# Single-head attention stages: plain fp32 products on 64 partitions, one batch on each half

## The edit

In both single-head attention stages, the transposed input of a pair now has batch 0's 64 features on partitions 0 to 63 and batch 1's on partitions 64 to 127, 256 columns wide in place of 512. Two transposes replace four. Q, K, scores and V are each one plain fp32 product per batch with a contraction of 64 partitions, taken from the unsplit weights, which stand on both halves of the partitions. Q and K of the two batches go to the two halves of the PSUM partitions; the scores of the two batches go to two banks, in the order query block, then batch; V and the output of the two batches go to two banks. All low parts, and VectorE's three instructions that made them, are gone, and GpSimd writes the transpose's input once, not twice. On TensorE the transposes of the input now stand ahead of the Q and K products.

```diff
--- before.py
+++ after.py
@@ -167,13 +167,13 @@
                              prm, cst, x_feat, x_tok, weights, small, consts, vmem,
                              x_in, w0_in, w_in, t_in, ctx, xh, xl, W)
         shared = (st6, mv, ve, rstd, xc, xd, xh, xl)
-        counts = phase_small_attention(nc, Scope(nc), sem, "l1", psum, T, shared, W, ident, neg_half, False,
+        counts = phase_small_attention(nc, Scope(nc), sem, "l1", psum, T, shared, w_raw, ident, neg_half, False,
                               zero1[:, 0:1], zero1[:, 0:1], None, prm("gamma"), float(L1_D) ** -0.5)
         phase_l2_attention(nc, Scope(nc), sem, psum, T, shared, W, ident, neg_half, zero1, prm("wo"))
         ffn_buffers = ffn_alloc(sb)
         counts2 = phase_ffn(nc, sem, "f2", psum, T, shared, W, prm, ident, cst, sel, neg_half, euler, ffn_buffers, None,
                            out_done)
-        phase_small_attention(nc, Scope(nc), sem, "l3", psum, T, shared, W, ident, neg_half, True,
+        phase_small_attention(nc, Scope(nc), sem, "l3", psum, T, shared, w_raw, ident, neg_half, True,
                               prm("bq"), prm("bk"), prm("bv"), None, float(D3) ** -0.5, counts)
         phase_ffn(nc, sem, "f3", psum, T, shared, W, prm, ident, cst, sel, neg_half, euler, ffn_buffers, out, out_done, counts2)
 
@@ -604,14 +604,14 @@
     last.then_inc(s_xd, 1)
 
-def phase_small_attention(nc, sb, sem, tag, psum, T, shared, W, ident, neg_half, normed, bq, bk, bv, gain, scale, counts=None):
+def phase_small_attention(nc, sb, sem, tag, psum, T, shared, w_raw, ident, neg_half, normed, bq, bk, bv, gain, scale, counts=None):
 
     bank = [psum[:, i, :] for i in range(8)]
     st6, mv, ve, rstd, xc, xd, xh, xl = shared
-    names = "stats aggr var rstd cent xd xt hi lo qk v qkhi qklo vc s max nm exp rz rg pt ptc o t"
+    names = "stats aggr var rstd cent xd xt xc qk v qkc vc s max nm exp rz rg pt ptc o t"
     s_ = counts if counts else {n: sem(f"sa_{n}") for n in names.split()}
     PAIRS = B // 2
     U = 2 * TB
@@ -623,9 +623,10 @@
         if not (isinstance(value, int) and value <= 0):
             eng.wait_ge(s_[name], value + before * per_step.get(name, 1))
 
-    qh = [sb(f"{tag}_qh{p}", [P, 2 * N], F32R) for p in range(2)]
-    kh = [sb(f"{tag}_kh{p}", [P, 2 * N], F32R) for p in range(2)]
-    kl = [sb(f"{tag}_kl{p}", [P, 2 * N], F32R) for p in range(2)]
+    xp = [sb(f"{tag}_xp{p}", [P, TB, 2, C]) for p in range(2)]
+    xt = [sb(f"{tag}_xt{p}", [P, N]) for p in range(2)]
+    qq = [sb(f"{tag}_qq{p}", [P, N]) for p in range(2)]
+    kk = [sb(f"{tag}_kk{p}", [P, N]) for p in range(2)]
     vs = [sb(f"{tag}_vs{p}", [P, U, C]) for p in range(2)]
     sm = sb(f"{tag}_sm", [P, U])
     nm = sb(f"{tag}_nm", [P, U])
@@ -634,8 +635,18 @@
     rg = sb(f"{tag}_rg", [P, U])
     pr = [sb(f"{tag}_pr{p}", [P, U, N]) for p in range(2)]
     pts = sb(f"{tag}_pts", [P, 2, TB, N])
-    XT, Q, K, S, PT = bank[0], bank[1], bank[2], bank[3:5], bank[5:7]
-    V, O = bank[7][:, 0:U * C], bank[7][:, U * C:2 * U * C]
+    XT, Q, K, S, PT = bank[0][:, 0:N], bank[1][:, 0:N], bank[1][:, N:2 * N], bank[2:4], bank[4:6]
+    V = [bank[6 + u][:, 0:TB * C] for u in range(2)]
+    V_ALL = psum[:, 6:8, 0:TB * C]
+    O = [bank[6 + u][:, TB * C:2 * TB * C] for u in range(2)]
+
+    def batch(u):
+
+        return slice(u * C, (u + 1) * C)
+
+    def w_of(name, u):
+        lo = SECTIONS[f"{tag}_{name}"][0]
+        return w_raw[batch(u), lo:lo + C]
 
     with nc.Block() as block:
         @block.tensor
@@ -651,38 +662,39 @@
                                 last = nc.tensor.transpose(PT[u][:, t * N + a * P:t * N + (a + 1) * P],
                                                            pr[q][:, u * TB + a, t * P:(t + 1) * P], ident)
                     last.then_inc(s_["pt"], 1)
-                if live(s - 1, PAIRS):
-                    wait(pe, "lo", s)
-                    wait(pe, "qklo", s - 1)
-                    for o, w in ((Q, W(f"{tag}_q")), (K, W(f"{tag}_k"))):
-                        nc.tensor.matmul(o, w, xh[q][:, :], start=True, stop=False)
-                        last = nc.tensor.matmul(o, w, xl[q][:, :], start=False, stop=True)
-                    last.then_inc(s_["qk"], 1)
                 if live(s, PAIRS):
                     wait(pe, "xd", s + 1)
-                    wait(pe, "lo", s)
-                    for j in range(U):
+                    wait(pe, "xc", s)
+                    wait(pe, "qkc", s - 1)
+                    for j in range(TB):
                         last = nc.tensor.transpose(XT[:, j * P:(j + 1) * P],
-                                                   xd[p][:, j, :, :].rearrange("p a c -> p (a c)"), ident)
+                                                   xp[p][:, j, :, :].rearrange("p a c -> p (a c)"), ident)
                     last.then_inc(s_["xt"], 1)
+                if live(s - 1, PAIRS):
+                    if not live(s, PAIRS):
+                        wait(pe, "xc", s)
+                        wait(pe, "qkc", s - 1)
+                    for o, name in ((Q, "q"), (K, "k")):
+                        for u in range(2):
+                            last = nc.tensor.matmul(o[batch(u), :], w_of(name, u), xt[q][batch(u), :],
+                                                    start=True, stop=True)
+                    last.then_inc(s_["qk"], 1)
                 if live(s - 2, PAIRS):
-                    wait(pe, "qklo", s - 1)
+                    wait(pe, "qkc", s - 1)
                     wait(pe, "exp", s - 2)
-                    for u in range(2):
-                        k = slice(u * N, (u + 1) * N)
-                        for a in range(TB):
-                            o = S[u][:, a * N:(a + 1) * N]
-                            w = qh[p][:, u * N + a * P:u * N + (a + 1) * P]
-                            nc.tensor.matmul(o, w, kh[p][:, k], start=True, stop=False)
-                            last = nc.tensor.matmul(o, w, kl[p][:, k], start=False, stop=True)
-                        last.then_inc(s_["s"], 1)
+                    for a in range(TB):
+                        for u in range(2):
+                            last = nc.tensor.matmul(S[u][:, a * N:(a + 1) * N], qq[p][batch(u), a * P:(a + 1) * P],
+                                                    kk[p][batch(u), :], start=True, stop=True)
+                            if a == TB - 1:
+                                last.then_inc(s_["s"], 1)
                 if live(s - 1, PAIRS):
                     wait(pe, "vc", s - 1)
                     wait(pe, "t", s - 3)
-                    for j in range(U):
-                        o = V[:, j * C:(j + 1) * C]
-                        nc.tensor.matmul(o, xh[q][:, j * P:(j + 1) * P], W(f"{tag}_v"), start=True, stop=False)
-                        last = nc.tensor.matmul(o, xl[q][:, j * P:(j + 1) * P], W(f"{tag}_v"), start=False, stop=True)
+                    for j in range(TB):
+                        for u in range(2):
+                            last = nc.tensor.matmul(V[u][:, j * C:(j + 1) * C], xt[q][batch(u), j * P:(j + 1) * P],
+                                                    w_of("v", u), start=True, stop=True)
                     last.then_inc(s_["v"], 1)
                 if live(s - 3, PAIRS):
                     wait(pe, "ptc", s - 2)
@@ -691,9 +703,8 @@
                         wait(pe, "t", s - 3)
                     for u in range(2):
                         for a in range(TB):
-                            i = u * TB + a
                             for t in range(TB):
-                                last = nc.tensor.matmul(O[:, i * C:(i + 1) * C], pts[:, u, t, a * P:(a + 1) * P],
+                                last = nc.tensor.matmul(O[u][:, a * C:(a + 1) * C], pts[:, u, t, a * P:(a + 1) * P],
                                                         vs[q][:, u * TB + t, :], start=(t == 0), stop=(t == TB - 1))
                     last.then_inc(s_["o"], 1)
             steps(pe, 4, PAIRS, PAIRS + 3, step)
@@ -711,12 +722,12 @@
                 if live(s - 1, PAIRS):
                     wait(act, "qk", s)
                     wait(act, "s", 2 * (s - 2))
-                    nc.scalar.activation(qh[q][:, :], Q, ACT.Identity, bias=bq)
-                    nc.scalar.activation(kh[q][:, :], K, ACT.Identity, bias=bk).then_inc(s_["qkhi"], 1)
+                    nc.scalar.activation(qq[q][:, :], Q, ACT.Identity, bias=bq)
+                    nc.scalar.activation(kk[q][:, :], K, ACT.Identity, bias=bk).then_inc(s_["qkc"], 1)
                 if live(s, PAIRS):
                     wait(act, "xt", s + 1)
                     wait(act, "v", s - 1)
-                    nc.scalar.copy(xh[p][:, :], XT).then_inc(s_["hi"], 1)
+                    nc.scalar.copy(xt[p][:, :], XT).then_inc(s_["xc"], 1)
                 if live(s - 2, PAIRS):
                     wait(act, "pt", s - 3)
                     wait(act, "rz", s - 3)
@@ -747,16 +758,6 @@
```

(35 more changed lines are left out.)

## The program it belongs to

```python
# L1, on features: no norm, latent size 32
qk = jnp.einsum('oc,bcs->bos', w_qk, xf)
q, k = (qk[:, :LATENT], qk[:, LATENT:])
v = jnp.einsum('oc,bcs->bos', w_v, xf)
scale = 1.0 / LATENT ** 0.25
m = jax.nn.softmax(jnp.einsum('bcs,bct->bst', scale * q, scale * k), axis=-1)
a = jnp.einsum('bst,bct->bcs', m, v)
x = gamma * a + x
...
# L3, on tokens, of the layer-normed t; D = 64
q = jnp.einsum('bsd,ed->bse', x, Wq) + bq
k = jnp.einsum('bsd,ed->bse', x, Wk) + bk
v = jnp.einsum('bsd,ed->bse', x, Wv) + bv
scores = jnp.einsum('bqd,bkd->bqk', q, k) / jnp.sqrt(d)
out = jnp.einsum('bqk,bkd->bqd', jax.nn.softmax(scores, axis=2), v)
```

## The kernel as it stood

| | before |
|---|---|
| median of three runs | 873.02 us (870.42 to 873.5) |
| span of the profiled execution | 868.3 us |
| L1 stage, 144.5 to 209.0 us: TensorE, VectorE, ScalarE busy | 54.68, 43.39, 38.06 us; granted clock 0.87 |
| L3 stage, 622 to 703 us: TensorE, VectorE, ScalarE busy | 62.99, 54.00, 43.98 us; granted clock 0.80 |
| full steps of L1, 161.0 to 198.4 us: TensorE, VectorE, ScalarE busy | 37.17, 31.44, 28.02 us; granted clock 1.00 |
| full steps of L3, 641 to 678 us: TensorE, VectorE, ScalarE busy | 35.64, 33.26, 26.90 us; granted clock 1.00 |

### Profiler output for the unedited kernel

The page is one execution under the profiler, slowest core; times in us unless marked ns, Lnnn a source line. Parts: engine busy times, 40 slices in busy tenths (PEclk is TensorE's granted clock), DMA queues, the critical chain, the costliest instruction groups (busy, mean ns, idle before and its releaser), DMA issues. The chain is left out here.

```text
span 868.3 us, 14874 instructions
## 1 busy us (share of the span) xinstructions
PE 740.8 (85%) x4244; PEld 494.9 (57%) x4244; DVE 571.4 (66%) x1752; ACT 530.7 (61%) x1360; POOL 218.4 (25%) x405
## 2 busy tenths in 40 slices
PE   0628986896899999999669999999589589999997
PEld 0316875795767777777445454554389444555453
DVE  3589893685899999999535555552588545555542
ACT  0415552673788888888546666666177356666664
POOL 0052444100343443443221112110432212211100
PEclk9968685897999999999969999999689789999999
DMA  9500000000000000000000000000000000000000
GB/s 265 117 0 1 0 0 2 1 0 2 1 2 1 0 0 0 0 0 1 2 0 1 2 1 1 0 1 0 1 2 0 1 1 7 7 8 6 6 7 12
DMA packets 2115, 9.85 MB, mean 11 GB/s; under 512 B 276, under 2 KB 1432, under 8 KB 1560
## 3 DMA queue, kind: packets, MB, share of 16 engines
q1 hardware_dynamic: 2072, 9.34, 4.2%
HBM read 8.29 MB, written 1.05 MB: 11 GB/s over the span
## 5 line engine op out<-in xcount | busy, mean ns | idle before, releaser
L1248 ACT ACTIVATE ff_h<-psum,par 128x512 f32<-128x512 f32 x256 | 174.5, 688 | 106.5 <-PE psum L1172 104.8
L1182 PE MATMUL psum<-ff_h,par 128*64 128x512 f32 x512 | 138.7, 620 | 0.1
L962 ACT ACTIVATE l_pr<-psum,l_nm 128x256 f32<-128x256 f32 x256 | 118.5, 484 | 4.1 <-DVE l_nm L998 4.0
L1171 PE MATMUL psum<-xh,w_hl 128*128 128x512 f32 x256 | 115.7, 452 | 0.0
L1172 PE MATMUL psum<-xl,w_hl 128*128 128x512 f32 x256 | 102.8, 401 | 0.0
L1342 DVE TENSOR_TENSOR ff_part<-psum,ff_yb 128x512 f32<-128x512 f32 x48 | 33.2, 692 | 94.2 <-ACT ff_yb L1239 94.1
L596 POOL TENSOR_TENSOR rstd<-ve,neg_half 128x4 f32<-128x4 f32 (+1 forms) x40 | 35.5, 888 | 219.8 <-DVE ve L591 219.8
L1171 PEld LDWEIGHTS psum<-xh,w_hl 128*128 128x128 f32 x256 | 49.3, 193 | 71.8 <-ACT ff_h L1248 66.5
L995 DVE TENSOR_REDUCE l_sm<-psum 128x4 f32<-128x1024 f32 x64 | 78.2, 1222 | 3.4 <-PE psum L871 1.7
L883 PE MATMUL psum<-l_pr,l_wz 128*64 128x256 f32 x512 | 69.3, 391 | 1.3 <-POOL l_wz L1062 1.3
L870 PE MATMUL psum<-l_kh,l_qh 128*128 128x256 f32 x256 | 67.7, 296 | 0.8 <-ACT l_pr L962 0.8
(11 more groups left out here) (208 smaller groups left out, 1664.9 us busy)
## 6 DMA issues: line engine op xcount, KB each, us to landing
w_raw<-weights SPq DMA_DIRECT2D x2, 1508.0 KB, 26.6
xf<-x_feat SPq DMA_DIRECT2D x2, 1024.0 KB, 9.7
par<-small SPq DMA_DIRECT2D x1, 1312.0 KB
T<-x_tok SPq DMA_DIRECT2D x1, 1024.0 KB, 16.2
out<-T SPq DMA_DIRECT2D x8, 128.0 KB, 1.8
con<-consts SPq DMA_DIRECT2D x1, 499.5 KB
w_raw<-weights SPq DMA_DIRECT2D x2, 96.0 KB
vm<-vmem SPq DMA_DIRECT2D x1, 2.0 KB
```

Source lines behind the costliest of these rows:

```text
L962: last = nc.scalar.activation(pr[c][:, u, :], unit(c % 2, u), ACT.Exp, bias=nm[c][:, u:u + 1], scale=SCALE, accum_out=z[c][:, u:u + 1])
L1171: nc.tensor.matmul(HP[i % 2], w, xh[p][:, :], start=True, stop=False)
L1182: nc.tensor.matmul(Y[g % 2][u * C:(u + 1) * C, :], w2[:, b * C:(b + 1) * C], f["h"][(2 * m + u) % 4][:, :], start=(m % HB == 0), stop=(m % ...
L1248: nc.scalar.activation(f["h"][j % 4][:, :], HP[j % 2], ACT.Gelu, bias=b1[:, block_of(j):block_of(j) + 1]).then_inc(s_["gelu"], 1)
```

## A guess before measuring

A closed loop of 6.2 us per full step, from transposes to exponentials, was taken as unshortened, while VectorE's second loop went away. The sum 2 (L1 full steps) + 1 (last steps) - 9 (first steps) = -6 us gave 867 us, range 857 to 882.

## Measured

About level: a run takes 0.33% more time than it did.

| | before | after |
|---|---|---|
| median of 20 runs of each | 872.84 us | 875.39 us |
| ratio, 95% interval | | 1.0033 (1.0018 to 1.0048) |
| second comparison, 19 runs against 10 | 874.45 us | 876.75 us, ratio 1.0020 (0.9987 to 1.0052) |
| span of the profiled execution | 868.3 us | 870.2 us; in the second comparison 876.6 us |
| full steps of L1, 166.4 to 197.9 us: TensorE, VectorE, ScalarE busy | 31.40, 27.59, 24.03 us | 28.30, 15.73, 20.14 us |

The ratio leaves out one slow run of the changed kernel, 886.46 us at a granted clock of 0.863. The kernel became a little slower, although in the full steps every engine has less to do; the second comparison alone, whose interval holds 1, would not show it. The first view is the timeline of one full step of L1 after the change (start us, busy us, instruction, and the idle time of its engine before it); it answers to the earlier trace rows.

What follows compares the result with a forecast made beforehand.

Steps and rivals of the forecast that it cites:

- the band of 0.5 per cent: Whole kernel: time within 0.5% of the kernel before, chance 0.17; faster by over 0.5% had 0.61, slower 0.22.
- What follows the first steps: After the first steps of each stage: their 4.5 us gain taken as kept, with no term for TensorE's clock.
- The full steps: Full steps: L1 6.5 us each, 0.3 to 0.4 us more over some six steps, +2 us; L3 level.
- a closed loop: Full step: transposes, Q and K, scores, maximum, exponentials, next transposes; 6.2 us, which the change does not shorten.
- The maximum was to come 0.5 us later: Full step: scores' first bank complete only with the second, so VectorE's maximum starts about 0.5 us later.
- two transposes less: Full step: two input transposes fewer give back 0.2 us.
- The first steps: Start of each stage: low part, narrower copies, half of GpSimd's write and waits removed; 4.5 us gained, 9 for two.
- the wait behind the low parts in the second step: First steps: the wait behind L752, L755 and L757 disappears, nearly 3 us in the second step.
- The end: Last steps of both stages: add 1 us.
- The strongest way to the other side: Full steps: two batches' 64-partition products do not overlap, some 1.3 us more each, about 881 us; slower had chance 0.22.

## Afterwards

### Why the prediction was wrong

The prediction said 867 us, a gain of 6 us; measured were 875.39 us against 872.84, 0.33 per cent slower (0.18 to 0.48). That lies inside its range of 857 to 882 us but on the other side of the kernel before, and in the band of 0.5 per cent to which it gave a chance of 0.17. **The main cause: the change emptied VectorE and a part of TensorE, but in the full steps none of that time lay on the loop that sets them, and of the 7.0 us that the first steps won, half-clock steps and output products on TensorE took some 4 us back.** With nothing but TensorE's order changed, so that Q and K and the input transposes come ahead of the transposes of the probabilities, the changed kernel took 860.72 us, 1.56 per cent under the kernel before, with full steps of 5.64 us and TensorE busy for 20.00 of 20 us. The kernel before with the same order took 897.89 us. So the change did make time free; its own order did not use it.

- **What follows the first steps (the step that failed).** The prediction took its gain of 4.5 us a stage, up to the first transposes of the probabilities, as final and had no term for TensorE's clock. After the change TensorE waits 2.56 us for the first exponentials of L1, 1.04 us before, and then starts the first full step at a granted clock of 0.50: 7.99 us in place of 6.23. In L3 it is 7.86 in place of 7.27. The last output products of the stages took 3.04 and 3.34 us in place of 2.00 and 2.10. In one pair of profiles this makes 4.6 us (2.35 + 2.28), of which some 4.1 us are clock by an estimate: with extra transposes that keep TensorE busy ahead of them, the first full steps took 6.41 and 6.41 us after the change, and that of L3 took 6.04 before it (1.58 + 1.45 - 1.23 + 2.28). In a second profile of the same kernel two steps of each stage ran in part at half clock, and the stages took 7.1 us more still. The first of the two was not behind a fall: there the clock was 0.50 from the start of the stage until inside that step. The Trainium skill, in "TensorE: Matmul & The Clock Gate", under "What's actually happening", says that the number of matmuls that run at the slow clock at the start of a kernel varies from run to run of the same kernel. The traces show the like inside a kernel: 7.99 us and 9.18 us for the same step.
- **The full steps (the sum came out, in part by luck).** The prediction had a closed loop through transposes, Q and K, scores, maximum and exponentials that the change leaves as long as it was, and that is what the traces show: VectorE's low parts were 2.2 us of each step, and without them VectorE waits 2.6 us. It gave +2 us to L1 and nothing to L3. The five steps behind the first full one took 1.40 us more in L1, 6.32 us for one where it had been 6.04, and 0.53 us more in L3, 1.93 us together. The terms inside a step were less good. The maximum was to come 0.5 us later because the first bank of scores is complete only with the second; it starts 1.16 us behind the first score record in place of 0.75, but with the products of one batch issued ahead of the other's it still did so after 1.17 us, so that the reason given is not the cause, which stays open. And two transposes less took 0.03 us less in that step (0.32 for 0.35), not 0.2.
- **The first steps (mis-sized).** The prediction gave them 4.5 us a stage, 9 together. Up to the first transposes of the probabilities the two stages won 3.65 and 3.32 us, 6.97 together. It took the wait behind the low parts in the second step as nearly 3 us; in its own rows TensorE is idle there for 1.80 us.
- **The size of the clock's part.** With two dozen extra transposes in each stage, which keep TensorE busy where it idled and which nobody reads, the changed kernel took 868.77 us, 0.9942 of the kernel before (0.9921 to 0.9962). The same transposes brought the kernel before to 0.9966 (0.9944 to 0.9988). So about 8 us came back after the change, about 3 us before it. The difference of some 5 us is larger than the 2.55 us by which the change lost, and with both so treated the changed kernel stands at 0.9942 / 0.9966 = 0.998 of the other. These two ratios come from two comparisons and their intervals overlap, so that the 0.998 is not told apart from 1. The 0.58 per cent over the kernel before as it stood is near the 0.7 per cent of the forecast, but about 3 of its 5 us are clock that the kernel before had lost as well.
- **The end (mis-sized).** One microsecond was forecast for the last steps of both stages and 3.33 us came, of which 2.28 us are the half-clock output products; 1.05 us are left, as forecast.
- **The strongest way to the other side (not what happened).** The prediction put its risk on products over 64 partitions that do not overlap, 1.3 us for each full step. Q and K took 1.0 us for eight records and the scores 1.0 us, close to the 1.1 us forecast with overlap. The kernel became slower by another way, which the prediction did not name.

Adding up the one pair of profiles, the two stages give -6.97 + 2.35 + 1.93 + 1.05 + 2.28 = +0.64 us. The medians differ by 2.55 us. More half clock in the typical execution than in the profiled one, which was among the shortest of its 20, would explain the rest, and the second profile shows that it occurs; how often was not counted, and 0.99 us of difference between the profiles came ahead of L1.

### What to carry to other kernels

Before a change that frees an engine, write down the loop of waits that sets the step, and ask which of the freed instructions stands on it. If none does, look for an issue order that uses the freed time: work which does not need the late result (here Q and K) can stand ahead of the wait for it. Write the loop down anew for that order too: the same move cost the kernel before 2.7 per cent, because Q and K there waited for VectorE's low parts, up to 1.67 us in a step. Idle time on TensorE was not free here: look at its granted clock before and behind each new wait, and at the same step in two profiles. If useful work cannot fill a wait, a few products that nobody reads can be worth more than they cost, but in L1 of the kernel before, where the clock had come to full without them, they only delayed what came behind.

### What the runs showed of the hardware

- TensorE's clock fell to 1.2 GHz behind idle times of quite different lengths. After 2.56 and 2.61 us (changed kernel, L1 and L3) and 2.33 us (kernel before, L3) it went from 1.00 to 0.50. In the second profile of the changed kernel it also fell behind 0.71 us, once in each stage, and in the kernel with extra transposes once behind 0.72 us, while other steps behind 0.70 or 0.71 us kept 2.4 GHz. In the full steps of the kernel before, with TensorE busy for 31.40 of 31.50 us, and in the reordered one, 20.00 of 20.00 us, it stayed at 2.4 GHz.
- With ten transposes of the identity in front, the clock stayed at 1.00 through the 1.31 us of idle time that was left of the 2.56 us, and through the step behind it. So they counted for the clock here: without them TensorE was idle for 2.56 us in that place and the clock fell.
- Plain fp32 products on 64 partitions by 64 columns, batches on opposite corners, go some 1.6 times as fast as those that use all 128 partitions and columns. At full clock ten records of 128 partitions and 256 columns fill 2.00 us, 0.20 us each (kernel before, a product ahead of L1), while eight records of Q and K, also of 256 columns, take 1.01 us from the first to the next product, 0.13 us each (changed kernel, 174.01 to 175.02 us):

```profile
39.56 1.59 PEld L261 LDWEIGHTS psum<-nri,con 128*128 128x128 f32 x8 [0.32 <-DVE xf L348]
```

```profile
38.00:40.00 2.00, 2.00 (x10) 1.53 (x9) 1.00 (x2) 2.00 (x1) 0.00 (x0) 1.00 0.00 0
```

```profile
174.01 1.08 PE L679 MATMUL psum<-l_xt,w_raw 64*64 64x256 f32 x8
...
175.02 1.13 PE L687 MATMUL psum<-l_kk,l_qq 64*128 64x256 f32 x8
```

The Trainium skill, in "TensorEngine Tiling (Array Packing)", under "Key Properties", says that different tiles can load weights and multiply in parallel. These rows agree with it.

- V's eight records took 0.49 us in plain fp32 on 64 partitions each and 0.81 us before, in float32r on 128. Which of the two differences counts was not tested.
- With two score products of one batch issued together, ahead of the two of the other batch, the maximum of the first batch still began 1.17 us after the first record, as with the batches in turn (1.16 us). Why the first two did not finish sooner was not found.
